# Turning attention blocks from every second column, and moving them whole, in a four-layer graph network

## The chip, the cores and the metric

The kernel runs on one core of a Trainium2 chip. The metric is the device time of one execution in microseconds (us). An execution that was profiled gives its own time, and a trace of every instruction.

## What is computed

There are 16 graphs of 512 nodes with 256 features, and one 512x512 adjacency that all of them share. Four graph attention layers follow each other, each with a residual sum and a layer norm:

```
x = layernorm(x + L0(x))   # one head, 128 wide; its output beside its own projection
x = layernorm(x + L1(x))   # 8 heads of 32: softmax(mask(q k^T * scale)) v, then an output projection
x = layernorm(x + L2(x))   # one head, 256 wide: softmax(mask(leaky(src_i + dst_j))) Wh
x = layernorm(x + L3(x))   # 4 heads of 256, elu, then an output head, elu, and a two-layer FFN
```

All of it is in float32. Each attention needs the transpose of its 512x512 matrix of probabilities as an operand of TensorE. For the 8 heads of L1 and the 4 heads of L3 this transpose is what the change is about.

## The kernel before

A graph goes through five parts: `a` (layer L0), `f` (L1 and L2), `b` (the four heads of L3), `c` (the output head of L3) and `e` (the FFN and the last norm). In one iteration of the outer loop, `a` works for graph t+2, `f` for t+1, `b` for t, and `c` and `e` for t-1. The order in which an engine takes steps of the five parts is written out by hand in `TURNS` (lines 74 to 85), one list per engine; `take_turns` (line 92) follows it. Nothing is ordered at run time: an engine that waits in one step holds back all its later steps.

The transpose of a 512x512 matrix has three stages. Its four tiles of 128 rows lie in `Z`, one per tile in `b` and one per head in a round of `f` (a round is one tile of rows for four heads; L1 has 8 rounds, rounds 0 to 3 for the first four heads and 4 to 7 for the others).

1. ScalarE makes the exponentials (L717 for `b`, L728 for `f`).
2. VectorE turns 32x32 blocks inside each tile with one transpose instruction (L912, `turn_blocks`), into `S`. The columns of one block are not neighbours: a block takes every fourth column of 128.
3. SyncE issues DMAs that spread each quarter of the partitions of `S` over 128 partitions (L384), into `ptb` or `ptf`. There are two halves of two tiles, with four DMAs of 128 KB each.

Then TensorE multiplies: `attn` of `b` at L552, `hattn` of `f` at L584, which reads four rounds at once. `S` has one copy for `f` and one for `b`. So the first turn of a round waits until the first half of the round before has been moved, and the third turn until the second half has (`moved`, line 302, waited for at line 910). `ptb` has one copy too, and SyncE waits for the product that read it last (line 370). `ptf` holds four rounds; from round 4 on SyncE waits for the first `hattn` (line 375).

The head of `b` that follows needs VectorE for the maxima (L894), for the scaled output (L970) and for the elu (L940); a round of `f` needs it for the maxima of its four heads (L902). Between L970 and L940 ScalarE runs two passes (L749, L752).

The order on SyncE, one graph: x_in, rounds 0 to 3 of `f`, turn 0 of `b`, rounds 4 and 5, turn 1 of `b`, rounds 6 and 7, turns 2 and 3 of `b`, the store; each round and turn in two halves.

Of the kernel before, what the change touches and what calls it, by code (L numbers as in the profile page):

```python
# [13 lines left out]
P = 128  # L14
B, N, D = 16, 512, 256
T = N // P
# [5 lines left out]
Q = 32  # L22
G4 = P // Q
# [7 lines left out]
B_HEADS = H3 + 1  # L31

# [20 lines left out]
def back_stages():  # L53
    s = [("xbeta", 0), ("xpose", 0), ("wh", 0), ("fbc", 0), ("wh", 1), ("exp", 0)]
    for h in range(H3):
# [107 lines left out]
def graph_layers(nc, x, adj, w, out):  # L163
    ctx = ExitStack()
    with ctx:
        def sb(name, shape, dt=F32):
            return ctx.enter_context(nc.sbuf_tensor(name, shape, dt))

        def sem(name):
            return ctx.enter_context(nc.semaphore(name))  # L170
# [36 lines left out]
        Z = {p: sb(f"Z{p}", [P, T, N]) for p in "fb"}  # L207

        S = {p: sb(f"S{p}", [P, 2, G4, T // 2, T, Q]) for p in "fb"}
# [28 lines left out]
        s_moved_f = [sem(f"f_blocks_moved{k}") for k in range(2)]  # L238
        s_moved_b = [sem(f"b_blocks_moved{k}") for k in range(2)]
# [62 lines left out]
        def moved(part, n, half):  # L302

            return (s_moved_b if part == "b" else s_moved_f)[half], 16 * G4 * (n + 1)
# [29 lines left out]
        def _(sp):  # L334
# [22 lines left out]
            def steps(part, b, stages):  # L357
                for stage, h in stages:
# [5 lines left out]
                    if stage in ("turn", "round"):  # L364
# [15 lines left out]
                        for half in range(2):  # L380
                            tiles = slice(T // 2 * half, T // 2 * (half + 1))
                            sp.wait_ge(*turned(part, n, tiles.stop - 1))
                            for a in range(G4):
                                sp.dma_start(dst[:, a, tiles].rearrange("p t j r -> p (t j r)"),  # L384
                                             S[part][Q * a:Q * (a + 1), half].rearrange("p c t j r -> p (c t j r)")
                                             ).then_inc(moved(part, n, half)[0], 16)
                            yield
# [10 lines left out]
        def _(pe):  # L398
# [127 lines left out]
            def attn(part, h, b):  # L526
# [18 lines left out]
                else:  # L545
                    for half in range(2):
                        pe.wait_ge(*moved("b", turn_number("b", b, h), half))
# [24 lines left out]
            def hattn(m, b):  # L572

                for half in range(2):
                    pe.wait_ge(*moved("f", turn_number("f", b, T * m + T - 1), half))
# [298 lines left out]
        def _(dve):  # L874
# [31 lines left out]
            def turn_blocks(part, n, t, before):  # L906

                half, tile = divmod(t, T // 2)
                if tile == 0 and n > 0:
                    dve.wait_ge(*moved(part, n - 1, half))  # L910
                dve.wait_ge(probs[part].sem, before)
                dve.transpose(S[part][:, half, :, tile].rearrange("p c j r -> p j c r"),  # L912
                              Z[part][:, t].rearrange("p (j s c) -> p j c s", j=T, c=G4)
                              ).then_inc(turned(part, n, t)[0], 1)
                yield
# [229 lines left out]
```

## Time and profile before

| | us |
|---|---|
| median of 3 runs | 2755.68 (2753.54 to 2757.95) |
| profiled execution, its own time | 2753.54 |
| its span, first to last instruction | 2751.8 |
| TensorE matmul busy | 2320.5 (84%) |
| VectorE busy | 2024.7 (74%) |
| ScalarE busy | 1534.3 (56%) |

The busy time is a mean over the whole program. Between the loads of two following graphs (at 1284.88 and 1443.80) there are 158.9 us, and the middle of the program repeats this stretch. How such a stretch is made up is read from the timeline of each engine and from the busy time in windows, which stand further down.

### The profile page before, as it was taken

What the parts mean: (1) busy time and instruction counts of PE and PEld (TensorE: products, weight loads), DVE (VectorE), ACT (ScalarE), POOL (GpSimd) and SP (SyncE); (2) the same over time, 40 slices, a digit from 0 to 9 for tenths busy, and PEclk for the clock granted to TensorE, in tenths of its full rate; (3) what the DMA queues carried; (4) which work ended last, traced back from release to release, by engine and by line L of the source; (5) the groups of instructions that cost most, each with busy time, mean ns of one, the idle gap of its engine ahead of it and who ended that gap; (6) DMA issues with size and microseconds to landing.
All of it is one profiled execution on the core that took longest, in us unless ns stands there. A gap on an engine that the chain in (4) does not pass through costs nothing. (4 is left out here: it accounts for less than half of the span.)

```text
span 2751.8 us, 34051 instructions
## 1 busy us (share of the span) xinstructions
PE 2320.5 (84%) x10636; PEld 1495.3 (54%) x10636; DVE 2024.7 (74%) x4497; ACT 1534.3 (56%) x3461; POOL 242.7 (9%) x183
## 2 busy tenths in 40 slices
PE   6478989888898988889898888989898897978766
PEld 4244646556464655656465564646466464644634
DVE  4658597786959788696978869697886959688352
ACT  3336474664747466464746647464664747465432
POOL 0000000010110101011010101001010100101000
PEclk7688999999999999999999999989999999989888
DMA  5415052432515244251524324152432415143010
GB/s 163 96 46 131 23 138 55 100 93 62 123 31 135 57 100 93 62 123 31 138 54 100 92 68 117 41 129 58 100 88 69 116 38 139 46 100 85 23 46 16
DMA packets 231762, 228.65 MB, mean 83 GB/s; under 512 B 26272, under 2 KB 226208, under 8 KB 231200
## 3 DMA queue, kind: packets, MB, share of 16 engines
q1 hardware_dynamic: 231584, 226.48, 34.3%
q8 instruction: 87, 1.43, 0.2%
q14 instruction: 91, 0.75, 0.1%
HBM read 16.66 MB, written 8.39 MB: 9 GB/s over the span
## 5 line engine op out<-in xcount | busy, mean ns | idle before, releaser
L912 DVE STREAM_TRANSPOSE Sf<-Zf 128x512 f32<-128x512 f32 x512 | 534.3, 1092 | 40.8 <-DMA ptf<-Sf 40.0
L552 PE MATMUL b_ring<-ptb,whb 128*128 128x512 f32 x1024 | 473.9, 612 | 36.9 <-issue 32.7
L728 ACT ACTIVATE Zf<-Zf,GQ 128x512 f32<-128x512 f32 x512 | 364.4, 714 | 185.5 <-DVE GQ L902 185.4
L902 DVE CUSTOM_DVE_ANT_0 Zf<-s_ring,mask 128x512 f32<-128x512 f32 x512 | 325.0, 691 | 33.5 <-PE s_ring L568 33.3
L488 PE MATMUL b_ring<-W,xtb 128*128 128x258 f32 x1024 | 296.5, 431 | 54.2 <-DVE pre L970 36.4
L552 PEld LDWEIGHTS b_ring<-ptb,whb 128*128 128x128 f32 x1024 | 194.3, 196 | 258.9 <-issue 250.9
L894 DVE CUSTOM_DVE_ANT_0 Zb<-Zb,mask 128x512 f32<-128x512 f32 x320 | 208.5, 680 | 140.1 <-ACT Zb L709 140.1
L488 PEld LDWEIGHTS b_ring<-W,xtb 128*128 128x128 f32 x1024 | 202.5, 211 | 178.0 <-DVE pre L970 59.8
L694 ACT ACTIVATE whb<-b_ring 128x258 f32<-128x258 f32 x320 | 118.4, 379 | 297.9 <-PE b_ring L498 213.5
L912 DVE STREAM_TRANSPOSE Sb<-Zb 128x512 f32<-128x512 f32 x256 | 266.4, 1106 | 6.1 <-ACT Zb L717 6.1
L568 PE MATMUL s_ring<-qkt 32*128 32x512 f32 x1024 | 157.9, 687 | 107.4 <-DVE GQ L902 105.6
L717 ACT ACTIVATE Zb<-Zb,Gb 128x512 f32<-128x512 f32 x320 | 228.4, 722 | 17.7 <-DVE Gb L894 16.4
L498 PE MATMUL b_ring<-W,ht 128*128 128x258 f32 x1024 | 228.1, 380 | 0.8 <-issue 0.8
L970 DVE TENSOR_TENSOR pre<-b_ring,rzbb 128x512 f32<-128x512 f32 x128 | 84.9, 684 | 189.8 <-PE b_ring L552 108.4
L709 ACT ACTIVATE Zb<-b_ring,whb 128x512 f32<-128x512 f32 x320 | 198.7, 683 | 31.7 <-PE b_ring L433 31.3
L498 PEld LDWEIGHTS b_ring<-W,ht 128*128 128x128 f32 x1024 | 192.7, 189 | 30.0 <-issue 1.6
L749 ACT ACTIVATE ex<-pre 128x1024 f32<-128x1024 f32 x80 | 84.4, 1055 | 154.0 <-DVE pre L970 153.9
L584 PE MATMUL x_ring<-ptf,whf 128*32 128x512 f32 x1024 | 136.9, 682 | 8.0 <-issue 7.8
L537 PE MATMUL b_ring<-whb,ptb 128*128 128x256 f32 x512 | 122.6, 395 | 13.7 <-ACT xtb L694 10.3
L860 POOL COPY rzx<-rzs 128x512 f32<-128x512 f32 x32 | 29.9, 934 | 1151.8 <-DVE rzs L928 1151.8
L568 PEld LDWEIGHTS s_ring<-qkt 32*128 32x128 f32 x1024 | 43.9, 194 | 145.4 <-issue 143.6
L940 DVE SCALAR_TENSOR_TENSOR ht<-ex,pre 128x1024 f32<-128x1024 f32 x64 | 83.1, 1298 | 52.8 <-ACT ex L752 52.8
(121 smaller groups left out, 3614.3 us busy)
## 6 DMA issues: line engine op xcount, KB each, us to landing
ptf<-Sf SPq DMA_DIRECT2D x1024, 128.0 KB, 2.7
ptb<-Sb SPq DMA_DIRECT2D x512, 128.0 KB, 2.7
x_in<-x_dram SPq DMA_DIRECT2D x16, 512.0 KB, 3.6
out_dram<-ob SPq DMA_DIRECT2D x16, 512.0 KB, 2.6
W<-w_dram SPq DMA_DIRECT2D x2, 1024.0 KB, 11.9
Zb<-adj_dram SPq DMA_DIRECT2D x1, 1024.0 KB, 6.5
ht<-w3t_dram SPq DMA_DIRECT2D x1, 1024.0 KB, 7.2
ht<-w4t_dram SPq DMA_DIRECT2D x1, 1024.0 KB, 9.4
```

What stands on the lines that cost most here:

```text
L488: last = pe.matmul(job.bank[:, t % per * n:(t % per + 1) * n], src[:, k, t * P:(t + 1) * P], wt, start=k == 0, stop=k == K - 1)
L498: last = pe.matmul(jobs["c", b, "wh", H3, t].bank[:, 0:D + 2], ht[:, k, t * P:(t + 1) * P], W4[:, k, :], start=k == 0, stop=k == H3 * K - 1)
L537: last = pe.matmul(job.bank[:, t % per * n:(t % per + 1) * n], pt(part, h)[:, j, t * P:(t + 1) * P], whs[:, j, 0:n], start=j == 0, stop=j ...
L552: last = pe.matmul(job.bank[:, :], whb[:, h % 2, j, k * P:(k + 1) * P], ptb[:, :, :, j, :].rearrange("p a t r -> p t a r"), start=j == 0, ...
L568: pe.matmul(job.bank[:, :], qkt[rows, 0, m, t * P:(t + 1) * P], qkt[rows, 1, m, :], start=True, stop=True).then_inc(job.full, 1)
L584: last = pe.matmul(job.bank[DH * g:DH * (g + 1), :], whf[:, j, DH * h:DH * (h + 1)], ptf[:, :, :, g, j, :], start=j == 0, stop=j == T - 1)
L709: act.activation(z[:, t, :], job.bank[:, :], ACT.Prelu, bias=whs[:, t, n:n + 1], alpha=slope(part)).then_inc(done, 1)
L717: act.activation(z[:, t, :], z[:, t, :], ACT.Exp, bias=G[part][:, which(part, h), t:t + 1], scale=-1.0, accum_out=ZS[part][:, which(part, ...
L728: act.activation(z, z, ACT.Exp, bias=GQ[:, q % 2, g:g + 1], scale=-1.0, accum_out=zs1[:, t, HG * m + g:HG * m + g + 1]).then_inc(probs["f" ...
L894: dve.tensor_tensor_reduce(z[:, t, :], z[:, t, :], mask[:, t, :], -1.0, 3e38, ALU.add, ALU.min, G[part][:, which(part, h), t:t + 1]).then_ ...
L902: dve.tensor_tensor_reduce(Z["f"][:, g, :], job.bank[:, :], mask[:, t, :], -SCALE, 3e38, ALU.add, ALU.min, GQ[:, q % 2, g:g + 1]).then_inc ...
L912: dve.transpose(S[part][:, half, :, tile].rearrange("p c j r -> p j c r"), Z[part][:, t].rearrange("p (j s c) -> p j c s", j=T, c=G4)).the ...
```

## The change

A block is now taken from every second column of 64, and not from every fourth of 128. `S` changes its shape for that. One DMA spreads 32 partitions over 64 and not over 128, with rows of 2 KB where there were rows of 1 KB; it still carries 128 KB. There are eight DMAs per head or round, as before, but they are issued together, after the fourth turn. One semaphore per part takes the place of two. The first turn waits until all eight DMAs of the round before have landed, and the products wait for one count.

```diff
-        S = {p: sb(f"S{p}", [P, 2, G4, T // 2, T, Q]) for p in "fb"}
+        S = {p: sb(f"S{p}", [P, 2, 2, T, T, Q]) for p in "fb"}
...
-        def moved(part, n, half):
+        def moved(part, n):
 
-            return (s_moved_b if part == "b" else s_moved_f)[half], 16 * G4 * (n + 1)
+            return (s_moved_b if part == "b" else s_moved_f), 16 * 2 * G4 * (n + 1)
...
-                        for half in range(2):
-                            tiles = slice(T // 2 * half, T // 2 * (half + 1))
-                            sp.wait_ge(*turned(part, n, tiles.stop - 1))
-                            for a in range(G4):
-                                sp.dma_start(dst[:, a, tiles].rearrange("p t j r -> p (t j r)"),
-                                             S[part][Q * a:Q * (a + 1), half].rearrange("p c t j r -> p (c t j r)")
-                                             ).then_inc(moved(part, n, half)[0], 16)
-                            yield
+                        sp.wait_ge(*turned(part, n, T - 1))
+                        for a in range(G4):
+                            for u in range(2):
+                                sp.dma_start(dst[P // 2 * u:P // 2 * (u + 1), a].rearrange("p t j r -> p (t j r)"),
+                                             S[part][Q * a:Q * (a + 1), u].rearrange("p c t j r -> p (c t j r)")
+                                             ).then_inc(moved(part, n)[0], 16)
+                        yield
...
-                half, tile = divmod(t, T // 2)
-                if tile == 0 and n > 0:
-                    dve.wait_ge(*moved(part, n - 1, half))
+                if t == 0 and n > 0:
+                    dve.wait_ge(*moved(part, n - 1))
                 dve.wait_ge(probs[part].sem, before)
-                dve.transpose(S[part][:, half, :, tile].rearrange("p c j r -> p j c r"),
-                              Z[part][:, t].rearrange("p (j s c) -> p j c s", j=T, c=G4)
+                dve.transpose(S[part][:, :, :, t].rearrange("p u c j r -> p j (u c) r"),
+                              Z[part][:, t].rearrange("p (ju s c) -> p ju c s", ju=2 * T, c=2)
                               ).then_inc(turned(part, n, t)[0], 1)
...
-    "sp": "9f 2b 4f 2b 4f 4b 1e",
+    "sp": "4f 1b 2f 1b 2f 1b 1f 1b 1e",
```

All five lists of `TURNS` are new. What of the new order matters here:

- SyncE: x_in, rounds 0, 1, 2 of `f`, turn 0 of `b`, rounds 3, 4, turn 1 of `b`, rounds 5, 6, turn 2 of `b`, round 7, turn 3 of `b`, the store.
- VectorE: between the turns of rounds 0 and 1 stand the four maxima of round 1 and one reciprocal; between those of rounds 1 and 2 the maxima of round 2 and three of `b`; the turns of head 0 of `b` stand ahead of round 3's, those of head 1 between rounds 4 and 5, those of head 2 between rounds 6 and 7, behind the elu of head 1.
- TensorE: head 0's `attn` ahead of the first `hattn`; head 1's `attn` between rounds 6 and 7; all of head 3's `wh`, the `zbc` of head 2, the `fbc` of head 3 and the whole `attn` of head 2 ahead of the second `hattn`, where the second half of that `wh` and the other three stood behind it.

## Rows read from the trace of the kernel before

**Rows 1.** The page's first part: span; busy us, share of span, instructions.

```profile
span 2751.8 us, 34051 instructions
PE 2320.5 (84%) x10636; PEld 1495.3 (54%) x10636; DVE 2024.7 (74%) x4497; ACT 1534.3 (56%) x3461; POOL 242.7 (9%) x183
```

**Rows 2.** Windows of one graph: length, busy PE, PEld, DVE, ACT, POOL; clock; DMA.

```profile
1284.60:1304.90 20.30, 18.80 (x86) 12.56 (x86) 8.70 (x21) 10.73 (x24) 2.36 (x1) 1.00 0.09 26
1304.90:1384.10 79.20, 65.46 (x304) 38.38 (x305) 74.25 (x146) 57.49 (x136) 6.57 (x4) 0.96 0.57 133
1384.10:1443.40 59.30, 55.41 (x275) 39.15 (x274) 42.74 (x116) 27.20 (x58) 6.21 (x6) 1.00 0.19 45
```

**Rows 3.** The page's groups: busy us, mean ns of one, idle before, releaser.

```profile
L912 DVE STREAM_TRANSPOSE Sf<-Zf 128x512 f32<-128x512 f32 x512 | 534.3, 1092 | 40.8 <-DMA ptf<-Sf 40.0
L902 DVE CUSTOM_DVE_ANT_0 Zf<-s_ring,mask 128x512 f32<-128x512 f32 x512 | 325.0, 691 | 33.5 <-PE s_ring L568 33.3
```

**Rows 4.** Timeline of VectorE, turns and maxima of one graph: start us, us.

```profile
1304.92 2.10 DVE L912 STREAM_TRANSPOSE Sf<-Zf 128x512 f32<-128x512 f32 x2
...
1309.57 0.68 DVE L902 CUSTOM_DVE_ANT_0 Zf<-s_ring,mask 128x512 f32<-128x512 f32 x1
...
1310.18 0.68 DVE L902 CUSTOM_DVE_ANT_0 Zf<-s_ring,mask 128x512 f32<-128x512 f32 x1
...
1312.03 2.12 DVE L912 STREAM_TRANSPOSE Sf<-Zf 128x512 f32<-128x512 f32 x2 [0.56 <-DMA ptf<-Sf]
...
1327.04 4.08 DVE L912 STREAM_TRANSPOSE Sf<-Zf 128x512 f32<-128x512 f32 x4
```

**Rows 5.** Timeline of VectorE in the first graph, where no other part runs.

```profile
54.34 3.99 DVE L912 STREAM_TRANSPOSE Sf<-Zf 128x512 f32<-128x512 f32 x4
...
61.25 2.06 DVE L912 STREAM_TRANSPOSE Sf<-Zf 128x512 f32<-128x512 f32 x2 [0.51 <-DMA ptf<-Sf]
...
68.15 2.06 DVE L912 STREAM_TRANSPOSE Sf<-Zf 128x512 f32<-128x512 f32 x2
```

**Rows 6.** Timeline of SyncE's queue in the same graph: issues, merged.

```profile
1307.41 26.86 SPq L384 DMA_DIRECT2D ptf<-Sf  x32
1336.96 5.08 SPq L384 DMA_DIRECT2D ptb<-Sb  x8
```

**Rows 7.** Lines L384 and L362: issue ns min/median/max; for L384 also us to landing.

```profile
L384 SPq DMA_DIRECT2D ptf<-Sf x1024: 542/606/1907, 56.4 to 2507.3; - x171
DMA to landing us min/median/max: 2.5/2.7/4.5
L362 SPq DMA_DIRECT2D x_in<-x_dram x15: 328/334/339, 34.0 to 2243.0; - x15
```

**Rows 8.** DMA view of 1209 to 1215: the queue's packets, MB, share of engines.

```profile
q1 hardware_dynamic: 1315, 1.19, 82.3%
```

**Rows 9.** Timeline of TensorE in the same graph: start us, us, line, count.

```profile
1336.45 4.99 PE L584 MATMUL x_ring<-ptf,whf 128*32 128x512 f32 x32 [0.32 <-issue]
...
1345.12 7.03 PE L552 MATMUL b_ring<-ptb,whb 128*128 128x512 f32 x16
...
1384.07 3.64 PE L584 MATMUL x_ring<-ptf,whf 128*32 128x512 f32 x32
1387.64 1.14 PE L488 MATMUL b_ring<-W,xtb 128*128 128x258 f32 x4
1388.62 0.60 PE L433 MATMUL x_ring<-ident,Zf 128*128 128x128 f32 x4
```

**Rows 10.** Timeline in the same graph: one pass of ScalarE, the elu of VectorE.

```profile
1355.72 1.06 ACT L749 ACTIVATE ex<-pre 128x1024 f32<-128x1024 f32 x1 [1.94 <-DVE pre L970]
...
1358.00 1.21 DVE L940 SCALAR_TENSOR_TENSOR ht<-ex,pre 128x1024 f32<-128x1024 f32 x1
```

**Rows 11.** Timeline of the last graph, where `b` runs alone.

```profile
2647.57 2.07 DVE L912 STREAM_TRANSPOSE Sb<-Zb 128x512 f32<-128x512 f32 x2
...
2656.92 8.72 PE L552 MATMUL b_ring<-ptb,whb 128*128 128x512 f32 x16 [4.08 <-DMA ptb<-Sb]
```

More of the change, by code:

```diff
@@ L237, in graph_layers @@
         s_turned_f, s_turned_b = sem("f_blocks_turned"), sem("b_blocks_turned")
-        s_moved_f = [sem(f"f_blocks_moved{k}") for k in range(2)]
-        s_moved_b = [sem(f"b_blocks_moved{k}") for k in range(2)]
+        s_moved_f, s_moved_b = sem("f_blocks_moved"), sem("b_blocks_moved")
         spread = Count(sem("spread"), K)
@@ L545, in attn @@
                 else:
-                    for half in range(2):
-                        pe.wait_ge(*moved("b", turn_number("b", b, h), half))
+                    pe.wait_ge(*moved("b", turn_number("b", b, h)))
                     for k in range(K):
@@ L572, in hattn @@
             def hattn(m, b):
-                for half in range(2):
-                    pe.wait_ge(*moved("f", turn_number("f", b, T * m + T - 1), half))
+                pe.wait_ge(*moved("f", turn_number("f", b, T * m + T - 1)))
                 if m == 0:
```

18 rows, old and new, of the table TURNS are left out of this document.

## The prediction

> **What bounds the kernel now.** I read the first part of the page, then the timelines of VectorE, SyncE and TensorE over one graph, then the busy time in three windows of that graph. TensorE is busy for 84% of the span and VectorE for 74% [rows 1], so neither is the bound throughout. The windows show why. They cut one graph's 158.8 us at the first turn of round 0 and at the start of the second `hattn` [rows 2]. In the first (20.3 us) and the third (59.3) TensorE works 18.8 and 55.4 us: it is the bound there. In the middle one, 79.2 us with all eight rounds, TensorE works only 65.5 us and VectorE 74.3. So VectorE and the moves hold the middle. Two things compete in it. One is VectorE's own work, of which a turn takes most: 1092 ns, against 691 ns for a maximum of the same 128x512 shape [rows 3]. The other is the loop from one round's first turn to the next one's, which goes through the moves. In the first graph nothing else runs and the loop alone shows: turns begin at 54.34, 61.25 and 68.15, thus 6.9 us apart, with waits for the move [rows 5]. In the middle of the program rounds 0 and 1 are 7.1 us apart, and the wait for the move is there too [rows 4].
>
> **Turns.** Starts of turns within a row are 1.02 us apart (four in 4.08), starts of maxima 0.61 [rows 4]. The changed turn reads with a step of two elements, which no row shows. Its bounds are 0.61 (as the maximum, which reads with a step of one) and 1.02 (no change; with two neighbours used at a time I see no reason for more). I take 0.61: the turn is the only VectorE instruction of this size here that reads with a step, and the only one at 1.02. That takes 48 x 0.41 = 19.7 us per graph off VectorE. The Trainium skill, page "SBUF — State Buffer", section "Door 1: The DMA port swizzle", says that a line of SBUF has 16 bytes and an access needs two hits in a line to run at full rate. By this a step of four floats pays and a step of two does not, which is the first bound; no run here shows it.
>
> **Moves.** The eight DMAs of a head take 5.08 us to issue [rows 6], thus p = 0.64 us from one to the next (0.606 of issue [rows 7] and a gap). That is a fixed pace, and the 16 DMA engines are 82% busy in such a train [rows 8]. The changed DMA has the same bytes and the same kind of source, with 64 rows of 2 KB for 128 of 1 KB. Its bounds: 0.37, as for the plain load of whole rows (0.334 [rows 7] and the gap), and 1.06, if writing to half the partitions doubled the time of the engines (0.82 x 0.64 x 2). The nearest row is the move's own: 0.542 where it is the first of a train, 0.606 behind another [rows 7]. I take p = 0.60 with half as many rows to make, and from 0.37 to 0.80 for the range. The landing, 2.7 us after the issue [rows 7], I leave as it is.
>
> **The loop of a round.** Before, only half of a round stood between its first turn and the next one's: two turns 2.05, 0.39 until SyncE issues (1307.02 to 1307.41 [rows 4, 6]), three more issues 1.92, the landing 2.7: 7.06, where the rows have 6.9 [rows 5]. After, it is the whole round: four turns 2.5, 0.39, seven more issues, the landing; with the same 0.15 off, **5.45 + 7p** = 9.65 us at p = 0.60. So the turns get 1.6 us shorter and the loop 2.75 us longer. Behind the waiting first turn stand, on VectorE, all the maxima and turns of both parts.
>
> **The middle window after.** I walk the new orders from the first turn of round 0 to the second `hattn`, taking at each step what comes last:
> - rounds 0 to 2, two loops: 10.9 + 14p;
> - round 2's turns, then on SyncE round 2's eight issues and, behind them, the eight of head 0: 5.45 + 15p;
> - head 0's `attn` 7.1 and `zbc` 0.6, then `hattn` (3.64 to 4.99; I take 4.6) [rows 9]: 12.3;
> - round 4's issues, which wait for that `hattn`, and head 1's behind them: 2.65 + 15p;
> - head 1's `attn`: 7.1;
> - its second L970 0.7, two passes of ScalarE 1.06 each, the elu 1.2 [rows 10], some 0.7 of hand-overs: 4.7;
> - head 2's turns and moves: 5.45 + 7p;
> - head 2's `attn`, which stands ahead of the second `hattn` now: 7.1.
>
> The sum is 55.65 + 51p, 86.3 us at p = 0.60, where the window had 79.2. TensorE's work in it grows from 65.5 to 75.8 and fits.
>
> **The third window after.** TensorE bounds it, and the new order takes work out of it: head 2's `attn` 7.1, half of a `wh` 2.1, two steps of 0.6 [rows 9], together 10.4. It becomes 59.3 - 10.4 = 49 us. The first window keeps its 20.3.
>
> **Sum.** A graph takes 20.3 + 86.3 + 49.0 = 155.6 us after 158.8: 3.2 less, for 15 graphs 49 us. The first graph runs its rounds alone: seven loops of 9.65 for 6.9 cost 19 us. In the last one four heads of `b` run alone: first turn to `attn` was 9.35 us [rows 11] and becomes 9.65, 1 us for four. Together 29 us less: 2753.5 - 29 = 2724.5 for the profiled execution. The median of the runs lies 2.1 us above it, so **2726 us**, 1.1% faster. Most of VectorE's 19.7 us per graph is lost again to the moves. Each 0.01 us of p is worth 15 x 0.51 us in the full graphs and 0.8 in the first and last, 8.4 us, and the gain is gone at p = 0.635.
>
> **Rivals.**
> - *The moves take the place of the turns.* Place: the train of eight issues in the 51 steps above; price: 8.4 us per 0.01 us; it decides from p = 0.635 on. For it: that is what the move's own rows show now (0.64), and the destination has half the partitions. Against: only 82% of the engines' time is used. At 0.64 it gives 2760, at 0.67 2785, at 0.75 2852. The page named above says in the same section that partitions 0 to 63 reach no more of the DMA side's ports than 0 to 31 do. By this the write side gets half its ports; the source has 32 partitions in both kernels. It would speak for the upper part of this rival, and no run here shows it.
> - *The turns get no faster.* Then 16 turns on the walk cost 0.41 each, 6.6 us per graph, with 18 us in the first and last graph: 117 us more, 2843. For it: all 768 turns have one form, so nothing in the trace tells the step from the instruction itself.
> - *The moves get much cheaper*, toward the plain load's 0.37. At p = 0.50 the sum gives 2642; from about 0.40 TensorE's 139.7 us of work per graph [rows 2] bounds it, with some 5 us of gaps: 2555. For it: half the packets. Against: a move behind another costs the same 0.606 each time, so it is not the data that sets the pace.
>
> **How the numbers follow.** Forecast, p between 0.57 and 0.62: 0.42, of which 0.32 faster, 0.05 same, 0.05 slower, since the walk leaves out small waits. Dearer moves: 0.23 (0.04 same, 0.19 slower). Turns no faster: 0.13, slower. Cheap moves: 0.22, faster. Within 0.2%, which is about what a measurement here can tell from no change, is thus 0.09; faster 0.54, slower 0.37. The forecast's own range is 2700 to 2745. For 8 in 10 it reaches from 2600 (p = 0.45) to 2850 (p = 0.75, or the turns unchanged); what lies outside is the cheapest moves, and dear moves together with slow turns.
>
> **What would show it.** In the profile after: a turn of about 690 ns; issues of moves about 0.60 us apart; turns of the first graph's rounds 9.65 us apart, with waits for the move of 4 us; VectorE busy near 1710 us; the middle window near 86 us and the third near 49. A turn near 1090 ns, a pace outside 0.57 to 0.62, or a third window that keeps its 59 us would each make the prediction wrong.

## The result, and the profile after

The changed kernel takes 2804.36 us (median of 4 runs, 2797.63 to 2807.6) where the kernel before, run beside it, takes 2756.81. The ratio is 1.017, its 95% interval 1.0145 to 1.0195. The prediction was 2726 us, faster; the time lies inside its wide range of 2600 to 2850, on the wrong side of no change. The profiled execution took 2801.21 us, 47.7 more than that of before; its span is 2799.4.

The first rows of the page and its groups for the turn (L908), `attn` of `b` (L550) and the maxima (L891 those that read `Z`, L899 those of `f`'s rounds), to hold against [rows 1, 3]. Columns: busy us, mean ns of one, idle us before and the releaser:

```profile
span 2799.4 us, 33861 instructions
PE 2318.0 (83%) x10636; PEld 1506.7 (54%) x10636; DVE 1794.7 (64%) x4497; ACT 1543.5 (55%) x3461; POOL 277.2 (10%) x183
...
L550 PE MATMUL b_ring<-ptb,whb 128*128 128x512 f32 x1024 | 481.3, 621 | 102.5 <-DMA ptb<-Sb 96.5
L891 DVE CUSTOM_DVE_ANT_0 Zb<-Zb,mask 128x512 f32<-128x512 f32 x320 | 281.5, 906 | 251.6 <-ACT Zb L706 251.5
L908 DVE STREAM_TRANSPOSE Sf<-Zf 128x512 f32<-128x512 f32 x512 | 322.0, 681 | 169.4 <-DMA ptf<-Sf 167.6
...
L899 DVE CUSTOM_DVE_ANT_0 Zf<-s_ring,mask 128x512 f32<-128x512 f32 x512 | 328.3, 679 | 45.9 <-PE s_ring L566 45.6
```

A turn takes 681 ns in place of 1092, as forecast. But it now waits 167.6 us for moves in place of 40.0, and `attn` of `b` waits 96.5 us for its own, where before it waited 4.1 (the page of before):

```profile
L552 PE MATMUL b_ring<-ptb,whb 128*128 128x512 f32 x1024 | 473.9, 612 | 36.9 <-issue 32.7 <-DMA ptb<-Sb 4.1
```

TensorE's matmuls are busy no longer than before (2318.0 and 2320.5 us), though the mean granted clock is lower (0.925 of full speed after 0.938), so the clock is not where the loss lies. The line of the moves (issue ns min/median/max):

```profile
L383 SPq DMA_DIRECT2D ptf<-Sf x1024: 537/600/1794, 57.0 to 2549.4; - x171
```

The issue was 606 ns before [rows 7]. With the gap behind it, the distance from one issue's start to the next in a train has a median of 0.643 us over some 1400 distances in the trace; before it was 0.648. So p hardly moved, where 0.60 was forecast.

The turns of the first graph (VectorE's timeline), beside [rows 5]:

```profile
54.45 2.48 DVE L908 STREAM_TRANSPOSE Sf<-Zf 128x512 f32<-128x512 f32 x4
...
64.25 2.49 DVE L908 STREAM_TRANSPOSE Sf<-Zf 128x512 f32<-128x512 f32 x4 [4.89 <-DMA ptf<-Sf]
...
73.93 2.49 DVE L908 STREAM_TRANSPOSE Sf<-Zf 128x512 f32<-128x512 f32 x4 [4.77 <-DMA ptf<-Sf]
```

Four turns take 2.49 us, and the first rounds stand 9.7 to 9.8 us apart. The three windows of one graph, to hold against [rows 2] (columns as there):

```profile
1304.71:1325.38 20.67, 19.14 (x88) 12.72 (x87) 8.83 (x22) 10.99 (x25) 0.00 (x0) 1.00 0.09 26
1325.38:1416.43 91.05, 75.52 (x332) 44.42 (x332) 70.89 (x164) 65.40 (x153) 12.57 (x7) 0.93 0.52 128
1416.43:1465.06 48.63, 45.47 (x242) 33.72 (x241) 31.62 (x97) 19.73 (x41) 5.07 (x4) 1.00 0.12 33
```

The first and the third window come out as forecast (20.3 and 49.0). The middle one takes 91.05, forecast 86.3.

**Where the 47.6 us of span lie.** I cut each trace at the first turn of round 0 of every graph, read from VectorE's timeline, and the graph again at the start of the second `hattn`. Columns: first graph; mean of the 14 that follow, with the middle and the remaining part (third window and the next graph's first); from the last graph's first turn to the end.

| us | first graph | one of 14 | its middle | remaining | the end |
|---|---|---|---|---|---|
| before | 132.2 | 159.8 | 80.4 | 79.4 | 328.4 |
| after | 151.3 | 159.9 | 89.2 | 70.6 | 355.3 |

The first graph costs 19.1 more (forecast 19), fourteen graphs 1.4 together (forecast 45 less), the end 26.9 more (forecast 2 less). These three are the loss. The middle of the program gains and loses 9 us per graph. A mean of such a table is good to about 1 us: the kernel before and a version that differs from it only at the end gave 159.8 and 160.7.

The end had not been looked at in the prediction. SyncE's timeline of after shows what happens there (start us, us, DMAs in one train):

```profile
2446.70 35.24 SPq L383 DMA_DIRECT2D ptf<-Sf  x32
2482.05 5.79 SPq L383 DMA_DIRECT2D ptb<-Sb  x8
2502.58 14.88 SPq L383 DMA_DIRECT2D ptf<-Sf  x16
2517.56 5.05 SPq L383 DMA_DIRECT2D ptb<-Sb  x8
2534.62 15.36 SPq L383 DMA_DIRECT2D ptf<-Sf  x16
2550.08 33.00 SPq L383 DMA_DIRECT2D ptb<-Sb  x16
```

Four rounds (x32) are issued ahead of head 0, not three. In the last iteration with rounds there is no next input to load; the step with that load yields nothing, and SyncE's list slips by one step of `f` against the lists of the other engines. Head 0 waits for round 3, and from its first turn to its `attn` there are 20.97 us instead of some 11.5; the next heads take 22.23, 18.32 and 15.92, where the other graphs have about 12, 10 and 15. From first turn to second `hattn` this graph takes 122.1 us, the others 89.2.

### The profile page after: what moved, and what is told of

Its sections match the earlier page's. It is cut to its first block, busy times and chain, and to the rows that moved or that the text cites. A ratio compares the mean times of both kernels' runs of the same rounds, so it can differ in the third digit from the quotient of the medians.

```text
span 2799.4 us, 33861 instructions
## 1 busy us (share of the span) xinstructions
PE 2318.0 (83%) x10636; PEld 1506.7 (54%) x10636; DVE 1794.7 (64%) x4497; ACT 1543.5 (55%) x3461; POOL 277.2 (10%) x183
## 4 chain that ended last, share of the span: by engine, by line
PE 51%; DVE 17%; SPq 12%; DMA 6%; issue 6%; ACT 6%; POOL 1%; DVEq 0%; ACTq 0%; POOLq 0%
SPq L383 12%; PE b_ring L550 8%; PE b_ring L497 8%; PE s_ring L536 5%; PE x_ring L432 5%; DMA ptf<-Sf 5%; DVE Sf L908 5%; PE s_ring L620 4%; PE s_ring L609 4%; PE b_ring L432 2%; DVE Zb L891 2%; PE s_ring L566 2%; PE b_ring L487 2%; PE s_ring L487 2%; DVE Zf L899 2%
## 5 line engine op out<-in xcount | busy, mean ns | idle before, releaser
L550 PE MATMUL b_ring<-ptb,whb 128*128 128x512 f32 x1024 | 481.3, 621 | 102.5 <-DMA ptb<-Sb 96.5
L891 DVE CUSTOM_DVE_ANT_0 Zb<-Zb,mask 128x512 f32<-128x512 f32 x320 | 281.5, 906 | 251.6 <-ACT Zb L706 251.5
L908 DVE STREAM_TRANSPOSE Sf<-Zf 128x512 f32<-128x512 f32 x512 | 322.0, 681 | 169.4 <-DMA ptf<-Sf 167.6
L550 PEld LDWEIGHTS b_ring<-ptb,whb 128*128 128x128 f32 x1024 | 194.7, 198 | 339.1 <-issue 213.4
L899 DVE CUSTOM_DVE_ANT_0 Zf<-s_ring,mask 128x512 f32<-128x512 f32 x512 | 328.3, 679 | 45.9 <-PE s_ring L566 45.6
L487 PE MATMUL b_ring<-W,xtb 128*128 128x258 f32 x1024 | 259.0, 397 | 29.2 <-ACT Zb L706 27.7
L487 PEld LDWEIGHTS b_ring<-W,xtb 128*128 128x128 f32 x1024 | 192.8, 196 | 99.1 <-issue 36.6
L908 DVE STREAM_TRANSPOSE Sb<-Zb 128x512 f32<-128x512 f32 x256 | 163.0, 687 | 5.0 <-ACT Zb L714 5.0
L864 POOL TENSOR_TENSOR RSf<-VEf,minus_half 128x4 f32<-128x4 f32 x48 | 62.1, 1294 | 752.8 <-DVE VEf L986 752.8
L714 ACT ACTIVATE Zf<-Zf,Gf 128x512 f32<-128x512 f32 x128 | 91.8, 723 | 66.0 <-DVE Gf L891 66.0
L581 PE MATMUL x_ring<-ptf,whf 128*32 128x512 f32 x1024 | 121.0, 614 | 8.2 <-DMA ptf<-Sf 8.2
L432 PE MATMUL x_ring<-ident,ob 128*128 128x128 f32 x128 | 35.1, 433 | 110.6 <-DVE ob L936 110.6
L853 POOL TENSOR_TENSOR ob<-ob,B 128x1024 f32<-128x1024 f32 x16 | 37.5, 2345 | 878.1 <-PE x_ring L432 878.1
```

Of the source, the lines that this page charges most:

```text
L432: return pe.transpose(job.bank[:, col:col + width], src, ident[:, :])
L487: last = pe.matmul(job.bank[:, t % per * n:(t % per + 1) * n], src[:, k, t * P:(t + 1) * P], wt, start=k == 0, stop=k == K - 1)
L550: last = pe.matmul(job.bank[:, :], whb[:, h % 2, j, k * P:(k + 1) * P], ptb[:, :, :, j, :].rearrange("p a t r -> p t a r"), start=j == 0, ...
L714: act.activation(z[:, t, :], z[:, t, :], ACT.Exp, bias=G[part][:, which(part, h), t:t + 1], scale=-1.0, accum_out=ZS[part][:, which(part, ...
L891: dve.tensor_tensor_reduce(z[:, t, :], z[:, t, :], mask[:, t, :], -1.0, 3e38, ALU.add, ALU.min, G[part][:, which(part, h), t:t + 1]).then_ ...
L899: dve.tensor_tensor_reduce(Z["f"][:, g, :], job.bank[:, :], mask[:, t, :], -SCALE, 3e38, ALU.add, ALU.min, GQ[:, q % 2, g:g + 1]).then_inc ...
```

## The experiments

The theories at this point. Theory: turns are worth what their time says, the moves (whole rounds, at an unchanged pace) take it back, and the slipped list adds its part. Rivals: the turns were hidden all along; or the new order, not the moves, is the loss; and for the pace, that the pattern of the move sets it.

**The slipped list, in both kernels (`a_slot`, `b_slot`).** The step keeps its place when it has nothing to load:

```diff
-                    if (part, stage, h) == ("f", "norm", 0) and b < B - 1:
-                        sp.wait_ge(normed["f"].sem, normed["f"].at(b, T))
-                        sp.dma_start(x_in[:, :, :], x[b + 1]).then_inc(x_loaded.sem, 16)
+                    if (part, stage, h) == ("f", "norm", 0):
+                        if b < B - 1:
+                            sp.wait_ge(normed["f"].sem, normed["f"].at(b, T))
+                            sp.dma_start(x_in[:, :, :], x[b + 1]).then_inc(x_loaded.sem, 16)
                         yield
```

> The changed kernel, with one line moved: in the last iteration that has rounds, where there is no next input to load, SyncE's list still yields at the place of that load. Computes the same. Theory (SyncE's list slips by one step there: it issues round 3 before head 0 of b, b's four heads come late, and this graph takes 191.2 us where the others take 159.8): the graph comes back to about 165, the whole to about 2780 (2775 to 2788). Rival (the last graphs are long because b's heads run there without f's work to cover the longer moves, whatever SyncE's order): within 5 us of 2804.

> The kernel before, with the yield of a_slot (SyncE's list keeps the place of the missing load in the last iteration with rounds). Computes the same. Theory (the slip is there before too, but costs less: this graph takes 166.8 us where the others take 159.6, and b's first head's turn-to-attn 17.0 instead of 10.3): 2745 to 2752. Rival (the slip costs the kernel before nothing, halves and shorter trains cover it): 2755 to 2759.

`a_slot`: 2769.83 us, ratio to before 1.0033 (1.0016 to 1.005), thus 35 us less than after, more than expected. The end falls from 355.3 to 320.7 and nothing else moves (151.4 and 159.9 for the other two columns). SyncE's timeline at the same place, three rounds and then head 0:

```profile
2448.61 24.80 SPq L383 DMA_DIRECT2D ptf<-Sf  x24
2473.51 5.07 SPq L383 DMA_DIRECT2D ptb<-Sb  x8
2478.62 19.78 SPq L383 DMA_DIRECT2D ptf<-Sf  x16
```

The slip is shown as a cause, and the changed kernel without it is still 0.3% slower than before. `b_slot`: 2758.12 us, ratio 0.9989 (0.9967 to 1.0011). In its trace the last graph with rounds gets shorter (88.6 to 81.4 us up to the second `hattn`, the end 328.4 to 322.3), but the interval reaches from 9 us less to 3 more and lies across both expectations: inconclusive for the whole.

**What the turn alone is worth, in each kernel (`b_fast_turn`, `a_slow_turn`).**

```diff
-                              Z[part][:, t].rearrange("p (j s c) -> p j c s", j=T, c=G4)
+                              Z[part][:, t].rearrange("p (j c s) -> p j c s", j=T, c=G4)
```

```diff
-                              Z[part][:, t].rearrange("p (ju s c) -> p ju c s", ju=2 * T, c=2)
+                              Z[part][:, t].rearrange("p (j s c) -> p j c s", j=T, c=G4)
```

> The kernel before, its moves and order unchanged; the turns alone read their blocks from neighbouring columns, with a step of one element, so that the attention weights are taken from the wrong columns (same counts, sizes and engines). It isolates the turns' part of the change. Theory (the turn's cost is real and held the middle of a graph; the longer moves took the gain back): turns start 0.61 us apart, first graph's rounds about 6.1 us apart instead of 6.9 (-6 us there), the middle window 79.2 to about 72, whole 2630 to 2680. Rival (the turns were covered by other waits all along, so there was no gain that could be lost): 2740 to 2757.

> The changed kernel, with the turns reading every fourth column as before (they are written to the same places, so the blocks come out in the wrong layout); moves and order unchanged. The sum of the prediction for turns that get no faster: the loop of a round 9.7 to about 11.0, 16 turns on the path of each graph, +117 us, about 2920. Rival (the turns lie behind the moves' pace and do not count): under +30, below 2835.

`b_fast_turn`: 2633.87 us, ratio 0.9534 (0.9504 to 0.9564): 124 us less. A turn takes 689 ns, most rounds of the first graph stand 6.0 to 6.3 us apart, one of the 14 graphs takes 152.9. `a_slow_turn`: 3020.96 us, ratio 1.0938 (1.0908 to 1.0968): 217 more than after, where the sum said 117. So the turns were not hidden; that rival falls in both kernels. And one of the 14 graphs costs 14.2 us more (174.05), 13.1 of them in the middle, where my walk counted 16 turns x 0.41 = 6.6: the 14.2 are worth about 34 turns, of 48. The windows of a graph of `a_slow_turn`, the middle and what follows, and ScalarE's wait for VectorE's maxima in that middle (us in total, times, longest) point to why:

```profile
1429.10:1531.90 102.80, 76.95 (x332) 44.98 (x332) 88.09 (x162) 64.99 (x152) 12.58 (x7) 0.90 0.46 113
1531.90:1603.40 71.50, 66.56 (x329) 47.73 (x328) 42.85 (x123) 31.37 (x66) 4.97 (x4) 0.98 0.10 30
```

```profile
ACT Zf L725 <- DVE GQ L899: 12.0, 6, 3.5
```

VectorE is busy 88.1 of 102.8 us in the middle, and ScalarE waits 12.0 us for it there, against 2.8 in the middle of after shown above. With slow turns it is VectorE's whole list, turns of both parts and all else, that comes last at more steps than the one chain I walked. At how many was not counted.

**Moves with another pattern or another size (`a_plain_move`, `a_16_moves`).**

```diff
-                                sp.dma_start(dst[P // 2 * u:P // 2 * (u + 1), a].rearrange("p t j r -> p (t j r)"),
+                                sp.dma_start(dst[Q * a:Q * (a + 1), 2 * u:2 * u + 2].rearrange("p c t j r -> p (c t j r)"),
```

```diff
                             for u in range(2):
-                                sp.dma_start(dst[P // 2 * u:P // 2 * (u + 1), a].rearrange("p t j r -> p (t j r)"),
-                                             S[part][Q * a:Q * (a + 1), u].rearrange("p c t j r -> p (c t j r)")
...
+                                for w in range(2):
+                                    tiles = slice(2 * w, 2 * w + 2)
+                                    sp.dma_start(dst[P // 2 * u:P // 2 * (u + 1), a, tiles].rearrange("p t j r -> p (t j r)"),
+                                                 S[part][Q * a:Q * (a + 1), u, :, tiles].rearrange("p c t j r -> p c (t j r)")
...
```

> The changed kernel, its moves alone replaced: as many, with as many bytes each, but from 32 partitions to 32 partitions with a row of 4 KB each, instead of 32 partitions spread over 64 with rows of 2 KB. The blocks come to the wrong places. It asks what sets the pace p of a train of moves. If it is the pattern that SyncE has to unfold: p falls from 0.635 to about 0.37 to 0.40, a round's loop from 9.7 to 8, and TensorE becomes the bound: 2580 to 2640. If it is the issue or the bytes: p stays at 0.60 to 0.64 and the time within 20 us of 2804. From 16 rows of a place twice as long alone (half the packets again): p about 0.60, about 2775.

> The changed kernel with each move cut in two (64 KB instead of 128, rows of 1 KB), 16 to a round; all else the same. What sets the pace of 0.643 us in a train? If the issue of one move, whatever it carries: pace 0.60 to 0.65, a round's train 10.2 us instead of 5.06, rounds of the first graph about 14.8 us apart, whole about 3350. If the bytes (the 16 engines): pace 0.32 to 0.35, train 5.1 to 5.6, whole within 40 us of 2804.

`a_plain_move`: 2775.26 us, ratio 1.006 (1.0043 to 1.0077). With rows of 4 KB from 32 partitions to 32 the pace is 0.634, the landing 2.4 us in place of 2.7. `a_16_moves`: 3613.89 us, ratio 1.3098 (1.3044 to 1.3152). With half the bytes in a move the pace is 0.641. The line of the moves in `a_plain_move`, then in `a_16_moves`:

```profile
L383 SPq DMA_DIRECT2D ptf<-Sf x1024: 507/592/1892, 56.4 to 2521.7; - x171
```

```profile
L385 SPq DMA_DIRECT2D ptf<-Sf x2048: 537/598/1738, 57.2 to 3337.2; - x187
```

Rows and bytes hardly change it. The time of `a_16_moves` came out 264 us above what the first of its expectations summed: one of its 14 graphs takes 210.0 us, 50 more than in after, where 8 more issues for each head and round on the walk would make 36. TensorE's matmuls are busy 2514.9 us there after 2318.0, at a mean granted clock of 0.832 after 0.925; how much of the excess is theirs was not taken apart. The DMA view of two stretches with trains, 2449 to 2480 us of after and 3190 to 3230 of `a_16_moves` (packets, MB, the queue's share of 16 engines):

```profile
q1 hardware_dynamic: 2016, 3.31, 44.2%
```

```profile
q1 hardware_dynamic: 3530, 2.89, 28.9%
```

In after that is 0.442 x 31 us for 25 moves, 0.54 us of all engines for a move, in `a_16_moves` 0.289 x 40 for 44, 0.26 us. With less than half the work for the engines the pace is the same: what holds a train is the issue on SyncE, 0.59 to 0.61 us for a move of this kind, with 64 KB as with 128. (With 128 KB there is little below it: a cheaper issue would meet the engines at 0.54.) Whether that time is SyncE's own or that of what takes the DMA from it, these rows do not tell. Why the load of x_in issues in 0.334 [rows 7], and a move that is the first of a train in 0.51 to 0.54, is open. `a_plain_move` has the time of its third expectation, but not for that reason: the 29 us come with a pace 0.009 and a landing 0.3 us shorter: 6.0 in the first graph, 1.3 in each of the 14 and 6.6 at the end.

**Body and order exchanged (`a_old_order`, `b_new_order`, `b_fast_new`).** The lists of `TURNS` are exchanged for all five engines (SyncE's in the number of steps that fit); `b_fast_new` is `b_fast_turn` with the new lists. The diff of `a_old_order`:

```diff
-    "sp": "4f 1b 2f 1b 2f 1b 1f 1b 1e",
+    "sp": "5f 1b 2f 1b 2f 2b 1e",
...
```

> The changed kernel's turns and moves in the order of the kernel before (its lists for all five engines; SyncE's list has one step per round, heads at the same places). With b_new_order and the two kernels it makes a table of body by order. Theory (body and loop set the time; the new order lets a graph's last part run in 49 us instead of 59 and pays 7 of it in the middle): the changed body in the old order is slower still, 2830 to 2870. Rival (the new order is itself the loss, the body is a gain): under 2757.

> The kernel before's turns and moves (every fourth column, halves) in the order of the changed kernel. Theory (the order is worth some us by itself, the moves' missing halves are the loss; the slip in the last graph costs it less than the changed kernel): 2700 to 2750. Rival (the order is the loss): 2785 to 2830.

> b_fast_turn (turns from neighbouring columns, moves in halves) in the order of the changed kernel; the weights are taken from the wrong columns as there. With b_new_order, a_slow_turn and the changed kernel it completes the table of turn by move in the new order. Theory (in the new order turns cost about 13 us a graph and the missing halves 6): about 2705 (2680 to 2730). Rival (the new order was good and the whole moves alone spoil it): under 2634, the time in the old order.

Ratios: `a_old_order` 1.0733 (1.07 to 1.0766), `b_new_order` 1.0593 (1.056 to 1.0626), `b_fast_new` 0.9927 (0.9902 to 0.9953). The medians in a table, beside those above:

| us | old order | new order |
|---|---|---|
| moves in halves, turn with step 4 | 2757 (before) | 2922 |
| moves in halves, turn with step 1 | 2634 | 2741 |
| whole moves, turn with step 2 | 2961 | 2804 (after) |
| whole moves, turn with step 4 | not run | 3021 |

My expectations for the first two were far off (2850 and 2725), and the third (2705) was 36 us low. Orders are no part of their own with a price of their own: the new one costs a body with halves 107 to 165 us and saves one with whole moves 157. One way through the table adds up the change: turns -123, whole moves +327, order -157, together +47. The +327 holds more than the missing halves. `u_halves`, further down, has the moves of after to 64 partitions, in halves and in the old order, and takes 2684: so 277 us go with moving whole rounds, and the other 50 with the moves' pattern or with turns that take tiles in pairs. TensorE's matmuls are longer too, 2362.3 us busy in `a_old_order` after 2296.9 in `b_fast_turn`, at a mean granted clock of 0.908 after 0.940. So neither "the order is the loss" nor "the moves are, by a fixed amount" is right.

Line numbers of the old body are those of before, and `a_ring` has its own. Why whole moves cost so much in the old order is read from the waits of VectorE in one middle window, of `a_old_order` and then of `b_fast_turn` (us in total, times, longest):

```profile
DVE Sf L908 <- DMA ptf<-Sf: 23.0, 6, 5.5
```

```profile
DVE Sf L912 <- DMA ptf<-Sf: 5.8, 4, 2.3
```

Rounds stand 9.8 us apart in the former (four loops in a row), mostly 6.0 to 8.5 in the latter up to round 3. The middle takes 91.2 and 75.5 us, and what remains 80.1 and 77.5.

**One ring of two buffers for `f` and `b` (`a_ring`).** It takes `a_slot` and lets a set of turns write the buffer that was used two sets before:

```diff
+        def blocks(part, n):
+            return S["fb"[use[part, n] % 2]]
...
-                if t == 0 and n > 0:
-                    dve.wait_ge(*moved(part, n - 1))
+                k = use[part, n]
+                if t == 0 and k > 1:
+                    dve.wait_ge(s_moved[k % 2], 16 * 2 * G4 * (k // 2))
```

> a_slot, with the two buffers of turned blocks (one for f, one for b) used in turn by both, in the order of their turns: a set of turns waits for the moves of the set two before it, not for those of the one before it in its part. Computes the same. Theory (the first turn of a round waits for the whole round before it to be moved, and that wait took the turns' gain): in the first graph rounds stand 5 to 6 us apart instead of 9.7 (the issues' pace alone), 25 us less there; in the others round 1's wait goes, round 2's becomes shorter, some 4 to 8 us each; whole 2650 to 2710 after a_slot's 2770. Rival (the middle is held by the trains of issues and b's chain, the turns' waits are hidden): the first graph's gain alone, 2740 to 2755.

2726.59 us, ratio 0.9885 (0.9845 to 0.9925): 43 less than `a_slot`, between the two expectations. The first graph gained 24.2 us, as the theory said; one of the 14 graphs took 158.9 in place of 159.9, nearly as the rival said: 1 us each is about what such a mean is good to, but the 14 together are a third of the 38 us between the two profiled spans. The waits for moves went, and others took their place. In one middle window, `a_slot` and then `a_ring`:

```profile
DVE Sf L908 <- DMA ptf<-Sf: 8.1, 4, 5.1
```

```profile
DVE Zf L912 <- PE s_ring L578: 8.1, 4, 4.3
```

VectorE's timeline of `a_ring` shows the place: round 1 turns 4.9 us after round 0, and round 2 only 13.6 us behind that, because the scores of round 2 (L578) come late:

```profile
1291.20 2.49 DVE L922 STREAM_TRANSPOSE Sf<-Zf 128x512 f32<-128x512 f32 x4
...
1296.09 2.49 DVE L922 STREAM_TRANSPOSE Sb<-Zf 128x512 f32<-128x512 f32 x4
1302.86 0.69 DVE L912 CUSTOM_DVE_ANT_0 Zf<-s_ring,mask 128x512 f32<-128x512 f32 x1 [4.29 <-PE s_ring L578]
...
1309.73 1.89 DVE L922 STREAM_TRANSPOSE Sf<-Zf 128x512 f32<-128x512 f32 x3
```

And TensorE's timeline shows what stands ahead of them in its list, the product of `c` and four matmuls of a `wh`:

```profile
1293.51 7.29 PE L548 MATMUL b_ring<-whb,ptb 128*128 128x256 f32 x32
1300.63 1.03 PE L499 MATMUL b_ring<-W,xtb 128*128 128x258 f32 x4
1301.60 1.14 PE L578 MATMUL s_ring<-qkt 32*128 32x512 f32 x8
```

`b_fast_new` has the same shape without a ring (rounds 1 and 2 are 12 to 14 us apart in most graphs, the middle takes 87.7). In the new order TensorE's list gives out the scores at about the pace of the long loop, so a shorter loop buys little in the middle. The first graph, where nothing else stands in the lists, gains most from it.

**Fast turns with halves kept (`u_halves`, `u_slot`).** If the halves are the loss, they have to stay. A turn now takes one half of the columns (u) of two tiles, not all columns of one. After two turns the first four moves are complete in `S`. The moves are those of after, eight to a round. The order, the halves and the waits for moves are those of before. But a turn now needs the exponentials of two tiles, and a tile is free for ScalarE again only after the third turn (tiles 0 and 1) or the fourth:

```diff
-                half, tile = divmod(t, T // 2)
+                half, pair = divmod(t, T // 2)
...
-                dve.transpose(S[part][:, half, :, tile].rearrange("p c j r -> p j c r"),
-                              Z[part][:, t].rearrange("p (j s c) -> p j c s", j=T, c=G4)
+                tiles = slice(2 * pair, 2 * pair + 2)
+                dve.transpose(S[part][:, half, :, tiles].rearrange("p c t j r -> p (t j) c r"),
+                              Z[part][:, tiles].rearrange("p t n -> p (t n)").rearrange(
+                                  "p (j u s c) -> p u j c s", j=2 * T, u=2, c=2)[:, half]
```

> Turns from every second column and moves to 64 partitions, in halves again, in the order of the kernel before, with no more moves than before: a turn takes one half of the columns (u) of two tiles instead of all columns of one, so that after two turns the first four moves are complete in S and the next round's first turn waits for these four alone. Computes the same. Theory (the change lost its turns' gain only because a move then needs all four turns; with halves kept the gain of b_fast_turn, 2634, is to be had): 2630 to 2670; rounds of the first graph 6.1 to 6.5 us apart. Rival (two turns that need four tiles come late: the first turn waits for tile 1 and the second for tile 3, up to 1.4 us more on each round, and ScalarE gets the tiles back later): 2690 to 2740.

> u_halves with the yield of a_slot and b_slot (SyncE keeps the place of the missing load). Computes the same. In the trace of u_halves the last graph with rounds takes 86.4 us from its first turn to its second hattn where the others take about 78. Theory (the slip costs the old order about as much as is seen there): that stretch 78 to 80, whole 2672 to 2679. Rival (b_slot: the stretch falls, the whole doesn't, since later work takes the time back): stretch 78 to 80, whole 2681 to 2687.

`u_halves`: 2683.86 us, ratio 0.9723 (0.9689 to 0.9758), 2.8% faster than before and 121 us faster than after. `u_slot`: 2678.23, ratio 0.9711 (0.9685 to 0.9738). The slip's stretch falls from 86.4 to 76.9 us and the end from 325.3 to 314.0, but the two ratios lie within each other's intervals; as with `b_slot`, the whole does not settle it. `u_halves` lies 14 us above the upper end of the theory, and its first rounds stand 6.0 to 7.3 us apart, not 6.1 to 6.5. What the rival named is there: on the page the group of its turns waits longer in all than that of `b_fast_turn`, and as long for moves. `u_halves`, then `b_fast_turn`:

```profile
L912 DVE STREAM_TRANSPOSE Sf<-Zf 128x512 f32<-128x512 f32 x512 | 338.0, 691 | 166.7 <-DMA ptf<-Sf 111.2
```

```profile
L912 DVE STREAM_TRANSPOSE Sf<-Zf 128x512 f32<-128x512 f32 x512 | 332.8, 689 | 113.5 <-DMA ptf<-Sf 112.4
```

The other waits, 55.2 us, are for ScalarE's exponentials, of which a turn now needs two tiles; in the middle window of one graph they are 3.5 us:

```profile
DVE Sf L912 <- ACT Zf L727: 3.5, 5, 1.1
```

And ScalarE gets its tiles back later: its passes of L708 wait 53.0 us in all for turns (15 times), against 0.8 us in `b_fast_turn`. So the larger part of the turns' gain is to be had. The pairs are the likely cost of the 50 us to `b_fast_turn`; no run parts them from the moves' pattern.

## Why the prediction was wrong

Two terms of the sum failed. The pace p was taken at 0.60 and measured 0.643, worth 36 us by the sum's own weight and enough to turn the sign. The last graph with rounds was taken as one like the others, and the end cost 27 us more where the sum had 2 less. The mechanism, shorter turns in a longer loop that takes their gain back, is borne out by `b_fast_turn` and `a_old_order`; what the walk had wrong in its weights stands under the middle.

- **The turn: right.** 0.61 us from start to start, 681 ns each. The Trainium skill, page "SBUF — State Buffer", section "Door 1: The DMA port swizzle", says that an access needs two hits in a line of 16 bytes to run at full rate. The runs agree: a step of two floats runs like a step of one (681 and 689 ns), a step of four takes 1092.
- **The pace of the moves: wrong, and it alone decided the sign on paper.** I took p = 0.60 "with half as many rows to make". Nothing in the trace said that rows set it. The train I had read gives 0.64 [rows 6], the median over the trace of before is 0.648, and the experiments show that rows and bytes hardly matter (0.634 to 0.648). The prediction itself says, against its third rival, that "it is not the data that sets the pace", which speaks as much against 0.60. With the measured 0.643 the same sum gives 2726 + 4.3 x 8.4 = 2762, and that is the first rival, which I had given 0.23. `a_slot`, the change without the slip, measures 2770. That the two lie so close is in part luck: at this p the sum has the 14 graphs some 15 us shorter and the end 1 longer, `a_slot` has 2 longer and 8 shorter. Behind that rival I had put what the Trainium skill, page "SBUF — State Buffer", section "Door 1: The DMA port swizzle", says of partitions 0 to 63, that they reach no more ports of the DMA side than 0 to 31. That is not what made it true: the engines' time for a move is 0.54 us, below the pace, and halving it changed nothing.
- **The last graph with rounds: not looked at.** My "1 us for four heads" walked the last graph, in which `b` is alone, and not the one before it, in which the lists slip. It cost 35 us (`a_slot`) of the 78 by which the time lies above the forecast. The slip can be seen in SyncE's timeline of before too, 36 moves in one train where [rows 6] have 32:

```profile
2425.59 37.70 SPq L384 DMA_DIRECT2D ptf<-Sf  x36
```

- **The first graph: right, in part by luck.** 19 forecast, 19.1 measured. The loop is 9.7 us because its constant is smaller than taken (9.70 - 7 x 0.643 = 5.2, not 5.45) and p larger: two errors that cancel. And the seven loops are not alike: the one from round 4 to round 5 was 12.9 us before and is 13.7 now, the others grew by 2.5 to 3.4.
- **The third window: right** (49.0 and 48.63); the mean over 14 graphs of third and first window is 70.6, forecast 69.3.
- **The middle: nearly right in its sum, wrong in its weights.** 55.65 + 51 x 0.643 = 88.4; the mean is 89.2. But `a_slow_turn` shows turns to count 14.2 us and not 6.6, and `a_ring` and `b_fast_new` show the loops of rounds 0 to 2 hardly to count: when they are shortened, TensorE's list holds nearly the same time. `a_plain_move`, for which the walk says 51 x 0.009 + 5 landings x 0.3 = 2.0 us less per graph, gained 1.3, which is hardly more than the scatter. A single chain, walked at each step by what comes last, gives a time but not what a change of one step is worth, most likely because a second chain lies just behind the first.
- **VectorE busy 1710: wrong,** 1794.7; 73 of the 85 us are the maxima of L891, 281.5 us after 208.5 (see below). Their line before:

```profile
L894 DVE CUSTOM_DVE_ANT_0 Zb<-Zb,mask 128x512 f32<-128x512 f32 x320 | 208.5, 680 | 140.1 <-ACT Zb L709 140.1
```

For the sum by which the prediction missed the profiled execution, 76.7 us: p gives 14 x 51 x 0.043 = 31 by the walk's own weight, small waits in the 14 graphs some 15, the end 29. Only the last of these is shown by an experiment of its own (35 us in `a_slot`); how the first two divide stays open, since the walk's weight for p is itself in doubt.

## What to carry to other kernels

A faster step gives its gain only if the loop it stands in keeps its length: here -123 us of turns met +327 of moves, most of which had to do with waiting for the whole round, and a version that keeps the halves (`u_halves`) has 2684 us, against 2757 before and 2804 after. The two orders written by hand here each fit one body: judge body and order together, and where a step may issue nothing in the last iteration, look whether it still keeps its place. For a pace in a train of DMAs take the distance measured between issues of that very kind of DMA, and change it in a sum only if a row shows what it depends on.

## What the runs showed of the hardware

**A move in a train costs its issue.** From SBUF to SBUF, 64 KB or 128 KB, rows of 1, 2 or 4 KB, to 32, 64 or 128 partitions: 0.592 to 0.606 us of issue, 0.634 to 0.648 from one to the next; half the bytes, for which the 16 engines need half the time (0.26 us after 0.54), change the pace by 0.002 us.

**Maxima beside GpSimd's sums.** The maxima of L891 read two operands from SBUF (`Z` and the mask). Before they took at most 758 ns; after, their mean is 906. VectorE's and then GpSimd's timeline of after at such a place:

```profile
1410.98 0.68 DVE L891 CUSTOM_DVE_ANT_0 Zb<-Zb,mask 128x512 f32<-128x512 f32 x1
...
1411.59 2.84 DVE L891 CUSTOM_DVE_ANT_0 Zb<-Zb,mask 128x512 f32<-128x512 f32 x1
```

```profile
1410.73 3.16 POOL L847 TENSOR_TENSOR xb<-xb,BETA 128x1024 f32<-128x1024 f32 x1
```

The maximum that started at 1411.59 ends at 1414.43, 0.54 us after the sum at 1413.89. The other 14 pairs beside this sum are like it: the maximum that starts 0.25 us into the sum takes 0.68 us, as the 349 with no GpSimd work beside them do (0.686), and the one that starts 0.86 us into it takes 2.82 to 2.85. The 14 that start within the sum of L841 take 1.55 to 2.89. The sum of L847 is longer too, 3.13 to 3.16 us beside such maxima, 2.34 in the one graph where it has none beside it. Maxima of `f` (L899), which read one operand from PSUM, take 0.680 beside the sum of L841 (22 of them) and 0.679 alone. In the old order the sums lie beside maxima of `f` and beside none of the other kind; in the new one 69 of the other kind lie beside them: a cost of the order that no walk by durations of before can see. The Trainium skill, page "SBUF — State Buffer", section "SBUF: two separate sides", says that an operation of VectorE with two inputs in SBUF and a GpSimd operation that reads SBUF share a pair of ports which the one that starts first holds to its end. The second maximum of each pair agrees with that. The first does not, as the starts stand: the sum began 0.25 us ahead of it and did not hold it. The sum's extra 0.8 us would fit a sum that waited for this maximum in its turn, which no run here shows. What these 73 us of VectorE's time cost in the whole was not tried.
